# Gate groups moved ahead of up products on TensorE, and attention statistics behind silus on ScalarE, in a feed-forward/attention/feed-forward kernel

### What does this kernel compute?

```python
def ffn(x):                                   # x: (tokens, 128), after a layernorm
    q = (x @ w_queries.T).reshape(t, 2, h, n)
    sim = einsum('tphn,hkpn->pthk', q, keys)
    sx, ix = top_k(sim[0], 8); sy, iy = top_k(sim[1], 8)
    scores, pos = top_k((sx[..., :, None] + sy[..., None, :]).reshape(t, h, 64), 8)
    indices = take(ix * 128 + iy, pos)        # same 8x8 arrangement
    ew = silu(einsum('td,thkd->thk', x, down_embed[indices])) * softmax(scores)
    mlp = silu(x @ w_gate.T) * (x @ w_up.T) @ w_down.T
    return mlp + einsum('thk,thkd->td', ew, up_embed[indices])
def attn(x):                                  # after a layernorm
    q, k, v = split(rms_norm(x) @ w_qkv.T)
    w = exp(rms_norm(k)); kv = cumsum(w * v, 1); w = cumsum(w, 1)
    y = sigmoid(rms_norm(q)) * kv / (w + 1e-6)
    u, g = split(y @ w_swiglu.T)
    return (u * silu(g)) @ w_out.T
x = x + 0.5 * ffn(layernorm(x))
x = x + attn(layernorm(x))
x = x + 0.5 * ffn(layernorm(x))
```

### What does the change do?

On TensorE, `gates(n, 2)` is issued ahead of `experts_up(n, 1)`, and `gates(n, 3)` ahead of the attention's `mix_out` and `running_sums`, with `experts_up(n, 2)` behind these. On ScalarE, the attention's `mix_statistics` goes behind `take_down(n, 2)` and `take_h`, `take_sum` behind the exponentials, and `store_twice` ahead of `take_qkv`. VectorE, GpSimd and the DMA queue keep their order, and so does the use of the `stream` banks.

```diff
@@ TensorE, body @@
                     experts_up(n, 0, odd)
                     experts_down(n, 2, odd)
-                    experts_up(n, 1, odd)
                 for m in mixed(n, 3):
                     turn_h(m)
 
                 if cur:
                     gates(n, 2)
+                    experts_up(n, 1, odd)
                     experts_down(n, 3, odd)
                 if second and n > -2:
                     turn(n + 2)
-                if cur:
-                    experts_up(n, 2, odd)
+
+                if cur:
+                    gates(n, 3)
                 for m in mixed(n, 3):
                     mix_out(m)
                 for m in mixed(n, 2):
                     running_sums(m)
-
-                if cur:
-                    gates(n, 3)
+                if cur:
+                    experts_up(n, 2, odd)
                 for m in mixed(n, 0):
                     turn_z(m)
@@ ScalarE, body @@
                     statistics(n + 2)
-                for m in mixed(n, 0):
-                    mix_statistics(m)
 
                 if cur:
                     take_down(n, 2)
                 for m in mixed(n, 3):
                     take_h(m)
+                for m in mixed(n, 0):
+                    mix_statistics(m)
...
                     mix_rows(m)
-                for m in mixed(n, 2):
-                    take_sum(m)
...
                     act.activation(table_one[:], ones[:, 0:1], ACT.Silu)
+                for m in mixed(n, 2):
+                    take_sum(m)
...
                     take_sims(n + 2, 1)
+                if nxt:
+                    store_twice(n + 1, 1 - odd)
                 for m in mixed(n, 0):
                     take_qkv(m)
-                if nxt:
-                    store_twice(n + 1, 1 - odd)
                 for m in mixed(n, 0):
                     mean_squares(m)
```

### What did one profiled run look like?

How to read it: one execution, slowest core, us unless ns; L and a number is a source line. 1 busy time by engine, 2 the same in 40 slices (tenths; PEclk the granted TensorE clock), 3 DMA queues, 4 the chain that set the end, 5 groups by cost and what they waited for, 6 DMA issues and landing times.

```text
span 1747.7 us, 54514 instructions
## 1 busy us (share of the span) xinstructions
PE 1584.2 (91%) x21680; PEld 1418.0 (81%) x21680; DVE 1578.3 (90%) x6045; ACT 1038.6 (59%) x2820; POOL 364.9 (21%) x303
## 2 busy tenths in 40 slices
PE   3889999899999989899898998998989899899997
PEld 1778888897888888788797887887878798788887
DVE  5999999899998989989999988887888899999995
ACT  4556666565757646666665666666567655455441
POOL 3112211222021222202222112312330232011100
PEclk8999999999999999999999999999999999999999
DMA  5111110011110111111011110110111011110011
GB/s 168 26 26 26 27 26 12 16 26 26 26 32 3 25 32 26 32 26 26 8 26 32 26 32 2 26 32 1 26 32 26 2 32 32 32 26 19 22 32 38
DMA packets 34094, 48.59 MB, mean 28 GB/s; under 512 B 4528, under 2 KB 14896, under 8 KB 33712
## 3 DMA queue, kind: packets, MB, share of 16 engines
q1 hardware_dynamic: 33840, 45.11, 11.2%
HBM read 7.34 MB, written 4.19 MB: 7 GB/s over the span
## 4 chain that ended last, share of the span: by engine, by line
PE 45%; DVE 35%; ACT 10%; issue 6%; DMA 2%; SPq 1%; POOL 0%; ACTq 0%; DVEq 0%; POOLq 0%
PE acc L526 16%; DVE sg L1105 7%; PE gate L515 6%; DVE hot_b L1095 5%; DVE idx_y L960 4%; PE stream L491 3%; PE stream L429 2%; PE stream L492 2%; PE stream L493 2%; DVE idx_x L956 2%; DVE pos L986 2%; PE acc L530 2%; DVE vw L1076 2%; PE stream L442 2%; ACT unused L658 2%
## 5 line engine op out<-in xcount | busy, mean ns | idle before, releaser
L526 PE MATMUL acc<-upw,sg 128*128 128x128 f32 x4096 | 501.4, 282 | 24.2 <-DVE sg L1105 24.2
L526 PEld LDWEIGHTS acc<-upw,sg 128*128 128x128 f32 x4096 | 484.4, 197 | 33.7 <-DVE sg L1105 31.6
L610 ACT ACTIVATE sg<-stream 128x512 f32<-128x512 f32 x512 | 301.3, 596 | 198.5 <-PE stream L493 175.5
L1105 DVE TENSOR_TENSOR sg<-sg,gate 128x1024 f32<-128x1024 f32 x256 | 305.8, 1211 | 112.0 <-PE gate L515 112.0
L491 PE MATMUL stream<-xs,down 128*128 128x128 f16 x2048 | 356.3, 221 | 54.2 <-ACT sg L610 33.9
L493 PE MATMUL stream<-xs,down 128*128 128x128 f16 x2048 | 356.1, 221 | 0.0
L492 PE MATMUL stream<-xs,down 128*128 128x128 f16 x2048 | 356.1, 221 | 0.0
L515 PEld LDWEIGHTS gate<-vbd,hot_b 128*128 128x128 f16 x8192 | 260.1, 99 | 53.4 <-DMA vbd<-vw 45.6
L515 PE MATMUL gate<-vbd,hot_b 128*128 128x64 f16 x8192 | 268.4, 194 | 37.4 <-DMA vbd<-vw 23.6
L1095 DVE TENSOR_TENSOR hot_b<-iota_b,b 128x4096 f16<-128x4096 f16 x128 | 289.7, 2284 | 0.0
L491 PEld LDWEIGHTS stream<-xs,down 128*128 128x128 f16 x2048 | 202.2, 99 | 71.9 <-ACT sg L610 36.6
(11 more groups left out here) (145 smaller groups left out, 2707.6 us busy)
## 6 DMA issues: line engine op xcount, KB each, us to landing
vbd<-vw SPq DMA_DIRECT2D x128, 192.0 KB, 3.8
vbd<-vw SPq DMA_DIRECT2D x128, 64.0 KB, 2.0
out<-x_all SPq DMA_DIRECT2D x16, 256.0 KB, 3.5
sg<-down_t SPq DMA_DIRECT2D x1, 1024.0 KB, 8.3
x_all<-x SPq DMA_DIRECT2D x1, 512.0 KB, 4.6
sg<-w_gu_t SPq DMA_DIRECT2D x1, 256.0 KB, 6.3
w_qkv<-w_qkv_t SPq DMA_DIRECT2D x1, 192.0 KB, 2.8
sg<-w_queries SPq DMA_DIRECT2D x1, 128.0 KB, 4.0
```

The costliest lines, as they stand in the source:

```text
L526: pe.matmul(acc[:, t, :], sg[:, t % 2, a, :], upw[:, a, :], start=(a == 0), stop=False)
L610: act.activation(sg[:, t % 2, 4 * j:4 * j + 4, :].rearrange("p a t -> p (a t)"), bank(f"down {t}", m, j), ACT.Silu).then_inc(dn_out, 1)
L1105: dve.tensor_tensor(s, s, g, ALU.mult).then_inc(sg_d, 1)
```

### How long did it take before?

| | |
|---|---|
| time, median of 3 (lowest to highest) | 1746.75 us (1743.89 to 1748.92) |
| the profiled execution: own time, span | 1749.66 us, 1747.7 us |
| PE (TensorE matmul) busy | 1584.2 us, 91% |
| DVE (VectorE) busy | 1578.3 us, 90% |
| ACT (ScalarE) busy | 1038.6 us, 59% |
| POOL (GpSimd) busy | 364.9 us, 21% |
| chain that ended last | PE 45%, DVE 35%, ACT 10%, issue 6%, DMA 2% |
| mean granted TensorE clock | 0.979 of full speed |

### What did the forecast say?

The prediction took the gain as VectorE's idle time, as far as TensorE can keep up. About 30 us in the first part and 20 us in the full slots made 50: 1746.75 less 50, or 1697 us, range 1670 to 1732.

### Faster or slower?

Change in run time: -6.6%.

The kernel after takes 1631.55 us (median of 4 runs, 1630.06 to 1632.56), against 1747.58 us before (4 runs). The ratio is 0.9339, with a 95% interval of 0.9322 to 0.9355: 116 us less, more than twice the 50 us of the forecast. The profiled execution took 1632.56 us, with a span of 1630.6 us.

What follows compares the result with a forecast made beforehand.

Steps and rivals of the forecast that it cites:

- The forecast's fear: All 32 slots: late up products hold silus, late copies hold PSUM banks, TensorE stalls 1 us more each, 1775 us; slower 0.07.
- There TensorE, with about 30 us of waits for ScalarE, sets how much comes back: about 20 us: Slots with all four attention stages: VectorE waits 49.0 and 22.0 us, but TensorE's 16.0 and 14.5 us limit the gain.
- About 30 of the 44.5 us in the first part; the rest turns into other waits: First part: of VectorE's 44.5 us of waits for gates, about 30 come back; the rest becomes TensorE's or VectorE's waits.
- The discount: First part: only about 30 of 44.5 us counted as gain, because TensorE and VectorE are nearly level.

### Why was the prediction wrong, and where it was right?

**The cause.** The change took away stalls that TensorE, VectorE and ScalarE handed to each other. VectorE's waits for gates and for the doubled slots fell from 139.1 to 25.3 us, 113.8 of the 117.1 us by which the span shrank. The largest single part is ScalarE's: with the attention statistics alone put back ahead of tile 2's silus the kernel took 1679.21 us instead of 1631.55, 48 of the 116 us. The gates of tile 3 put back cost 29 us, those of tile 2 cost 12 us, and the doubled slots 6 us. These four make 95 us. Whether the other 21 us come from the later copy of the running sums, or from what the moves do only together, was not run.

**Direction and mechanism: right.** The forecast said that VectorE idles for gates behind up products, that TensorE stops 2.3 us for silus behind the statistics, and that these waits go. In a slot with all four attention stages idle times of 2.88, 2.82 and 2.59 us are gone, and TensorE waits for a silu nowhere (33.9 us before). The forecast's fear, that late up products hold the next silus or late copies hold banks, is not seen: up products no longer wait for anything (24.2 us before, 0.0 after), and TensorE waits 3.9 us in all for ScalarE (52.3 before). The sum of that fear was also off: 1 us more in each of 32 slots is 1779 us and not 1775.

**The step that failed: "There TensorE, with about 30 us of waits for ScalarE, sets how much comes back: about 20 us".** It is a term that was mis-sized. That TensorE sets the pace in those slots is right for the kernel after: with 9.7 us more VectorE work there they took only 2.2 us longer. But its room was not two rows of waits. In eight of these slots TensorE was not busy for 48.4 of 479.7 us, and after the change for 2.8 of 420.7 us; that is 45.6 us. The waits of TensorE in these slots before name nearly all of it, 48.2 us in eight rows. The forecast took the first two:

```profile
PE stream L491 <- ACT sg L610: 16.0, 7, 2.3
PE stream L491 <- ACT flipped L694: 14.5, 7, 2.8
PE acc L526 <- DVE sg L1105: 5.7, 8, 0.7
PE stream L405 <- DVE x_all L1137: 5.7, 5, 1.1
```

Of the other 17.7 us, 15.4 are waits for VectorE, which in these slots waited 45.3 us for gates itself; after the change all rows together are 2.9 us. TensorE also was busy 13.4 us less for the same work (431.3 to 417.9 us). Together that is 59.0 us, against 20 forecast: the forecast left out six rows, took a third off the two that it used without naming a row for it, and took the busy time as fixed.

**The term the forecast lacked: the clock.** With the attention statistics put back ahead of the silus, the gates behind one such stall took 3.48 us instead of 2.03, at a granted clock of 0.54 to 0.60; 9 of 15 such stalls were followed by this. Counted as (1 - granted clock) times length, the kernel before lost 19.6 us between 64 and 1536 us, 11.7 of them in the eight slots; the kernel after lost 5.1 and 1.7. So some 10 of the 13.4 us of busy time are clock. The Trainium skill, "TensorE: Matmul & The Clock Gate", Part 1 (the HAM clock gate), says that the array's clock has two levels, that the lower is the default, and that an idle array falls back to it. This trace agrees: 0.5 to 0.6 in the records behind a stop in which TensorE was busy 0.15 of 2 us, though 6 of the 15 stops had no such fall behind them.

**"About 30 of the 44.5 us in the first part; the rest turns into other waits": too low.** The first part gave 48.7 us. VectorE's idle time there fell from 50.6 to 4.9 us, so hardly anything turned into other waits. The discount was a guess and rested on no row. It fits half of the change better: with TensorE's order alone the first part gave 21.0 us. VectorE waited for no gates there any more, but 24.7 us for the doubled slots (4.2 before). ScalarE's moves are what kept that from happening.

**Nothing was forecast for the last slots.** They gave 9.4 us; VectorE's waits for gates fell there from 21.7 to 10.6 us.

### What carries over to other kernels?

When two engines are both 90% busy and wait for each other, size the gain by stretch, as span less the busy time of the engine that will set the pace there. Add up all rows of its waits and not the largest two, which were 30.5 of 48.2 us here, and look whether the granted clock makes its busy time longer than it need be. Move the producer's work that the other engine waits for in front of work that nobody waits for, on every engine of the loop at once: one engine's order alone gave 52 or 71 us of 117, and TensorE's order alone turned part of its gain into waits for ScalarE. A short stop of TensorE can be dearer than its length (9 of 15 were), so stops that come again in slot after slot are worth taking out early.

### What did the runs show of the hardware?

- A stop of TensorE of about 2.3 us was followed in 9 of 15 cases by about 3.5 us near half clock, some 1.7 us more. Before, these stops fell on the same place of the slots with attention statistics, and 17 stretches of 4 us lost 19.6 us in all. Executions of one kernel differ in this as well: with the doubled slots put back, spans of 1632.0 and 1637.5 us had mean granted clocks of 0.991 and 0.987.
- GpSimd's subtraction and VectorE's compare got in each other's way. With the attention statistics put back ahead of the silus, the 128x1024 compare took 1.65 us in 7 of 32 slots, each time when GpSimd's subtraction started just before it, and 684 ns in the others and in all 32 slots before and after (the timelines of VectorE and GpSimd):

```profile
532.70 1.65 DVE L998 TENSOR_TENSOR pick<-pos,first_pair 128x1024 f16<-128x1024 uint16 x1
```

```profile
532.64 1.17 POOL L848 TENSOR_TENSOR xs<-x_t,xs 128x512 f16<-128x512 f32 x1 [8.63 <-DVE pos L995]
```

The compare ended 0.54 us after the subtraction, a little less than the 0.68 us that it takes alone. The mean of the 32 compares rose from 684 to 896 ns, 6.8 us in all. The Trainium skill, "SBUF — State Buffer", Who interferes with whom, says that a VectorE instruction with two SBUF inputs contends with a GpSimd instruction that reads SBUF, that such contention is an exclusive lock, and that the order of issue decides which one is blocked. The rows agree nearly: 1.17 us minus 0.06 us of head start plus 0.68 us alone is 1.79 us, against 1.65 measured. They agree in the other direction too: with only TensorE's order changed, a subtraction that started 0.04 us behind the compare took 1.67 us, and the compare 0.69.
